# Where VectorE adds up a tile's output in the shared experts' first eight tiles

### What does this kernel compute?

```python
def _experts_mlp(x, g, W1, b1, W2, b2):
    xn = _rmsnorm(x, g)
    h = jnp.einsum('btc,ech->bteh', xn, W1) + b1
    h = jax.nn.gelu(h, approximate=False)
    return jnp.einsum('bteh,ehc->btec', h, W2) + b2
h_s = _experts_mlp(u, g_shared, W1_s, b1_s, W2_s, b2_s).sum(axis=-2)
scores = jax.nn.sigmoid(u @ centroids)
gpk, i_topk = jax.lax.top_k(scores, K)
gk = gpk / scores.sum(axis=-1, keepdims=True)
routed_all = _experts_mlp(u, g_routed, W1_r, b1_r, W2_r, b2_r)
routed_topk = jnp.take_along_axis(routed_all, i_topk[..., None], axis=2)
h_r = (gk[..., None] * routed_topk).sum(axis=-2)
return u + h_s + h_r
```

### Which lines change?

In tiles 1 to 7 VectorE calls `finish_early(t - 1)` after `extra(0)` of the tile's first half instead of before it. Tile 0 has no tile before it, and from tile 8 on the order is as before.

```diff
                 def shared_tile(t, n, extra=None):
                     for u in range(SHARED):
                         hidden(n + u, u, T["scale_s"])
+                        first = isinstance(t, int) and t < SPLIT
                         if u == SHARED - 1:
                             split(t + 1)
-                        elif reached(t, 1):
+                        elif reached(t, 1) and not first:
                             finish_early(t - 1)
                         if extra:
                             extra(u)
+                        if u == 0 and first and t:
+                            finish_early(t - 1)
```

### Where does the old version spend its time?

How to read it: one execution, slowest core, us unless ns; L and a number is a source line. 1 busy time by engine, 2 the same in 40 slices (tenths; PEclk the granted TensorE clock), 3 DMA queues, 4 the chain that set the end, 5 groups by cost and what they waited for, 6 DMA issues and landing times.

```text
span 1788.8 us, 44464 instructions
## 1 busy us (share of the span) xinstructions
PE 1657.4 (93%) x16182; PEld 1367.8 (76%) x16183; DVE 1327.1 (74%) x2636; ACT 832.5 (47%) x1634; POOL 704.6 (39%) x622
## 2 busy tenths in 40 slices
PE   3469997999999999789998999999999999999997
PEld 2447675666667667579997888899999999999886
DVE  2559997999999999779769877555555555555786
ACT  2135553555555555445543666444444444444442
POOL 1177766666676776533104774000000000000476
PEclk9779998999999999889999999999999999999998
DMA  7051020010000000032442765211111111111466
GB/s 216 23 137 54 21 69 20 23 67 22 21 21 39 20 20 20 20 122 85 158 137 85 265 228 172 72 53 47 47 48 52 47 47 47 47 47 53 137 203 178
DMA packets 101205, 142.53 MB, mean 80 GB/s; under 512 B 9720, under 2 KB 87880, under 8 KB 100680
## 3 DMA queue, kind: packets, MB, share of 16 engines
q1 hardware_dynamic: 92392, 118.87, 21.0%
q0 software_dynamic: 7872, 21.51, 3.7%
q10 hardware_dynamic: 832, 0.64, 0.1%
HBM read 87.62 MB, written 53.36 MB: 79 GB/s over the span
## 4 chain that ended last, share of the span: by engine, by line
PE 47%; DVE 4%; issue 2%; POOL 2%; DMA 1%; ACT 0%; POOLq 0%; DVEq 0%; SPq 0%; ACTq 0%
PE f_ps L1396 8%; PE f_ps L1397 7%; PE f_ps L1398 7%; PE f_y L1410 7%; PE f_y L1409 7%; PE f_y L1408 7%; POOL f_arena L1888 2%; PE f_t L1360 1%; DVE f_hl L1582 1%; PE f_logits L1367 1%; DVE f_hh L1580 1%; DMA out_dram<-f_arena 1%; PE f_pairs L1377 1%; DMA f_arena<-y_rows,slot 1%; DVE wr L1101 0%
## 5 line engine op out<-in xcount | busy, mean ns | idle before, releaser
L750 POOL TENSOR_TENSOR wr<-wr,head_of 128x1312 f16<-128x1312 f16 x130 | 305.7, 2371 | 125.7 <-DVE wr L817 118.8
L1489 ACT ACTIVATE f_hf<-f_ps,b1T_r,scale_r 128x256 f32<-128x256 f32 x384 | 196.1, 561 | 303.4 <-PE f_ps L1398 303.4
L1888 POOL DMA_INDIRECT f_arena<-y_rows,slot x82 | 85.6, 1044 | 600.5 <-DMA y_rows<-f_out 570.5
L1489 ACT ACTIVATE f_hf<-f_ps,b1T_s,scale_s 128x256 f32<-128x256 f32 (+1 forms) x336 | 169.1, 556 | 196.1 <-PE f_ps L1398 131.3
L1396 PE MATMUL f_ps<-f_xh,wr 128*128 128x256 f16 x768 | 209.3, 273 | 0.2 <-issue 0.2
L1408 PE MATMUL f_y<-wr,f_hh 128*128 x768 | 209.3, 273 | 0.0
L1398 PE MATMUL f_ps<-f_xh,wr 128*128 128x256 f16 x768 | 209.3, 273 | 0.0
L1410 PE MATMUL f_y<-wr,f_hl 128*128 x768 | 209.3, 273 | 0.0
L1409 PE MATMUL f_y<-wr,f_hh 128*128 x768 | 209.3, 273 | 0.0
L1397 PE MATMUL f_ps<-f_xl,wr 128*128 128x256 f16 x768 | 209.3, 273 | 0.0
L1396 PE MATMUL f_ps<-f_xh,w1s 128*128 128x256 f16 (+1 forms) x672 | 181.9, 273 | 7.1 <-DVE f_xl L1573 7.1
(11 more groups left out here) (287 smaller groups left out, 3788.8 us busy)
## 6 DMA issues: line engine op xcount, KB each, us to landing
f_arena<-in_L_ffn_W_r_dram SPq DMA_DIRECT2D x64, 512.0 KB, 5.0
slot_rows<-wr SPq DMA_DIRECT2D x16, 784.0 KB, 3.7
f_rows<-slot_rows SPq DMA_DIRECT2D x48, 256.0 KB
y_rows<-f_out SPq DMA_DIRECT2D x48, 256.0 KB, 2.2
wr<-in_L_ffn_W_s_dram SPq DMA_DIRECT2D x16, 512.0 KB, 4.5
wr<-in_txt_dram SPq DMA_DIRECT2D x2, 2048.0 KB, 14.1
part_rows<-f_out SPq DMA_DIRECT2D x15, 256.0 KB, 2.2
f_arena<-part_rows SPq DMA_DIRECT2D x15, 256.0 KB, 4.7
```

The costliest lines, as they stand in the source:

```text
L750: last = g.tensor_tensor(kbd[q][:, part], qk[q][:, 1, part].unsqueeze(1).to_broadcast([P, HG, SEQ]), head_of[:].unsqueeze(2).to_broadcast( ...
L1489: last = act.activation(hf[p % 2][:, j2, 0:cols], pair[p][:, j2, 0:cols], ACT.Gelu, bias=bias_of(2 * p + j2), scale=scale[:, 1:2])
L1888: g.indirect_dma_start(y[q][:, b], None, T["y"][:, :], bass.IndirectOffsetOnAxis(ap=T["slot"][:, which, t:t + 1], axis=0), bounds_check=NT ...
```

### How long did it take before?

| what | value |
| --- | --- |
| time, median of 3 | 1788.96 us |
| the profiled execution: its own time / its span | 1790.51 us / 1788.8 us |
| TensorE busy with matmuls | 1657.4 us (93%) |
| VectorE busy | 1327.1 us (74%) |
| ScalarE busy | 832.5 us (47%) |
| GpSimd busy | 704.6 us (39%) |
| share of TensorE / VectorE in the chain that ended last | 47% / 4% |
| mean granted clock of TensorE | 0.971 |

### What was predicted before the run?

TensorE was taken to bound the kernel up to 942 us, with late waits traced to VectorE's idle time. Waits of 3.9 us plus 0.9 us of clock gave 1788.96 - 4.8 = 1784.2 us, range 1782.4 to 1787.3.

### Faster or slower?

New time over old: 0.9978, so close to no change.

| kernel | median | runs | ratio, 95% interval |
| --- | --- | --- | --- |
| before | 1789.89 us (1787.74 to 1792.94) | 15 | 1 |
| after | 1786.5 us (1784.43 to 1787.28) | 15 | 0.9978 (0.9971 to 0.9986) |

A forecast was written before the change was run, and what follows sets the result against it.

The forecast's parts named there:

- Filling idle time brings nothing up to tile 5: Up to 942 us TensorE is busy 26.00 of 26 us, so filling VectorE's idle time before each finish gains nothing.
- the clock's term: Behind TensorE's wait for tile 8's split: granted clock 0.93 costs 1.8 us of 26, of which 0.9 us counted as gain.
- 2.9 us and 1.2 us of idle time pass on to the split, 3.9 us: VectorE, first halves of tiles 6 and 7: filling this idle time brings tile 8's split about 3.9 us earlier.
- TensorE's wait of 0.8 us in tile 7 goes, and about 1 us is left of the 4.1 us for tile 8: TensorE, tiles 7 and 8: the first wait vanishes and the wait for the split shrinks, 3.9 us together.
- The price, a later release of the output's PSUM tile: Tile 7's first half: the finish moves later, yet is done about 2 us before TensorE asks for the tile.
- The prediction's way to a slower kernel: Extra work longer than read: seven downs each wait some 0.6 us for their finish, about 1793 us; slower, chance 0.04.
- The gain lasts to the end, 4.8 us in all: Behind tile 8's split TensorE is the bound again, so the gain stays: 1788.96 - 4.8 = 1784.2 us.

### Why was the prediction right?

**The main cause.** Before, VectorE sat idle for 2.9 us in tile 6's first half and for 1.2 us in tile 7's, each time because the add-up of the last tile's output (the finish) stood next in its queue and TensorE's output wasn't ready, with work ready behind it: the choice of the experts, the start of each expert's slots, and the weights' reductions. VectorE had no other idle time from there to its split of tile 8's input, so these 4.1 us reached that split, for which TensorE waited 4.1 us. With the work in front of the add-up both idle times are zero and tile 8's split stands 198.05 us behind the first one (tile 0's) instead of 201.99. Behind that split the lower clock that had followed the long wait is gone too, another 1.1 us. The kernel's time went from 1789.89 to 1786.5 us. Moving the add-up in tiles 6 and 7 alone brought the whole gain (ratio 0.9967, 0.9955 to 0.998; 242.6 us from the first split to tile 10's, 247.6 before); moving it in tiles 1 to 5 alone brought nothing (1.0001, 0.9992 to 1.001).

**Filling idle time brings nothing up to tile 5: right.** TensorE has no gap there (busy for 135.00 of the 135 us from 795 us to 930). With the finish moved in tiles 1 to 5 alone 14.4 us of VectorE's idle time went and the kernel took as long as before. Of the 21.3 us that stood in front of the eight finishes of this kind only the 4.1 us mattered, and 0.9 us in tile 8, through which the lower clock worked (see the clock's term).

**2.9 us and 1.2 us of idle time pass on to the split, 3.9 us: right, though the sum hides a term.** 3.94 us were measured. The prediction did not say why 3.9 and not 4.1 us. That it is idle time as such which counts, and not an earlier start of the choice, showed when only the weights' reductions were put in front: the idle time fell by 3.2 us and the split came 2.8 us earlier, though the first half of the choice began no earlier and the starts of the slots only 1.0 us. (The second half of the choice and GpSimd's table did begin 2.3 us earlier there, by the idle time filled ahead of them; VectorE waited for GpSimd nowhere on the way to the split.) The term that the prediction didn't have: GpSimd fills its table of slots beside VectorE, and VectorE's instructions there took different times in different traces. Its split of the gelu's result just ahead of tile 8's split took 7.2 us after, 6.8 us before, and 6.3 us with the finish moved in tile 6 alone.

**TensorE's wait of 0.8 us in tile 7 goes, and about 1 us is left of the 4.1 us for tile 8: right.** The first is gone, and 1.2 us were left of the second.

**The clock gives back 0.9 us of the 1.8 us it cost: right in size, by a halving that the prediction didn't work out; 1.1 us was measured.** The time from tile 8's split to tile 10's has two values. It is 45.6 us before, with tiles 1 to 5, and with the reductions alone (45.3 us with tile 6 alone), which all show the lower level behind the wait, and 44.5 to 44.6 us in the four executions that don't: after, its repeat, tiles 6 and 7, and tile 7 alone. On TensorE's own account the clock is 1.7 us and the waits are 3.3 us; a part of what the clock gives back turns into a longer wait for tile 9's split (0.6 us before, 1.3 after), for which the prediction halved the term. So its two terms for TensorE, 3.9 us of waits and 0.9 us of clock, were off in opposite directions, and their sum, 4.8 us, fits better than either: that part is luck. How the lower clock reached VectorE stands in the traces as well: VectorE's finish in tile 8 waited 0.86 or 0.87 us for TensorE's output in the three executions at 45.6 us, 0.48 us in the one at 45.3 us, and not at all in the four others. In before, from VectorE's timeline:

```profile
984.73 0.75 DVE L1590 SCALAR_TENSOR_TENSOR f_out<-f_y,scale_s,wr 128x512 f32<-128x512 f32 x1 [0.87 <-PE f_y L1410]
```

**The price, a later release of the output's PSUM tile, isn't paid: right, with less room than forecast.** In tile 7's first half the finish ended at 958.02 us and TensorE's next work into that tile (down) began at 959.27:

```profile
959.27 0.27 PE L1408 MATMUL f_y<-w2s,f_hh 128*128 128x256 f16 x1
```

That is 1.25 us of slack, where the prediction had about 2. It left out that TensorE would come there earlier too: 1.0 us earlier, most of it the 0.8 us wait in tile 7 that is gone. In tile 1 the slack was as small, 1.2 us; in the other tiles it was 2.3 us or more. With the finish moved in tile 7 alone, VectorE ran later by its idle time in tile 6, and TensorE did wait 0.8 us for the finish. The prediction's way to a slower kernel was such a wait of some 0.6 us in each of seven tiles; after has one in none.

**The gain lasts to the end, 4.8 us in all: right within what could be measured.** The trace gives 5.0 us at tile 10's split, and the same 649 us later, where GpSimd starts to gather rows by DMA. The times gave 3.4 us (2.5 to 5.2), and 4.4 us in the repeat. The forecast 1784.2 us lies 2.3 us under the measured 1786.5; 0.9 us of that is that the kernel before measured 1789.89 us beside it and not the 1788.96 us that the sum started from. The other 1.4 us are open: the last 122 to 125 us, in which rows are gathered, took 124.0 us in the mean of the three profiles with the whole gain and 123.0 us in that of the five others, and scatter by 1.7 us among those five.

The Trainium skill, page "SBUF — State Buffer", section "Who interferes with whom", says that a VectorE instruction with two SBUF inputs contends with a GpSimd instruction that reads SBUF, since the second input comes through a port that both use. The traces agree: the instruction that makes the low half (`f_hl`, two inputs in SBUF) took 0.75 us alone and up to 1.25 us beside GpSimd's table of slots. The one that makes the high half (`f_hh`), with a single input there, lengthened as well, from 0.48 us to as much as 1.14. No run here took GpSimd's work away, so that it is the cause rests on the two happening together.

### What carries over to other kernels?

An in-order engine's wait costs what stands behind it, and only where that engine is the one the others wait for next: look for the late wait (here one of 4.1 us for a split), go back along the engine that caused it to its last idle times, and count those alone. Then ask whether work that is ready stands behind the thing waited for, and how long the thing itself may be put off; here until TensorE needs the output's tile again, 5.5 us after the finish could begin, of which 1.25 us were left. Two idle times in a row on one chain have to be filled together: with the first one filled alone, 2.1 of its 2.9 us came back at the next.

### What did the runs show of the hardware?

The granted clock does not follow the length of the wait alone. Windows around tile 8's split, first of before (wait 4.1 us, ended at 972 us),

```profile
968.00:972.00 4.00, 0.23 (x3) 0.00 (x0) 3.93 (x6) 1.74 (x4) 3.58 (x6) 1.00 0.00 0
972.00:976.00 4.00, 3.63 (x21) 2.65 (x22) 3.76 (x9) 1.02 (x2) 0.14 (x1) 0.64 0.00 0
```

of the kernel with the finish moved in tile 6 alone (3.1 us),

```profile
966.00:970.00 4.00, 0.96 (x9) 0.61 (x7) 3.93 (x7) 1.56 (x4) 3.20 (x5) 0.91 0.00 0
970.00:974.00 4.00, 3.95 (x25) 3.05 (x26) 3.76 (x8) 1.02 (x2) 0.00 (x0) 0.66 0.00 0
```

and of that with it moved in tile 7 alone (2.3 us, and 0.8 us some 6 us earlier):

```profile
966.00:970.00 4.00, 2.70 (x25) 2.17 (x23) 3.93 (x5) 1.51 (x3) 3.61 (x6) 1.00 0.00 0
970.00:974.00 4.00, 3.02 (x28) 2.71 (x29) 3.79 (x9) 1.21 (x3) 1.54 (x4) 1.00 0.00 0
```

With only the weights' reductions in front of the finish the wait was 2.3 us as well, and the clock was 0.57 in the 4 us behind it. So it fell in or behind waits of 4.1, 3.1 and 2.3 us, and stayed up behind another of 2.3 us and behind those of 1.2 us. The fall is short: full clock is back some 3 to 4 us after the wait's end. It is the lower of the two levels, 1.2 GHz instead of 2.4: the matmuls start 0.21 us apart instead of 0.11. Before, it took 1.7 us from TensorE, by windows of 2 us behind the wait (0.46 + 1.00 + 0.26, the missing share of each):

```profile
972.00:974.00 2.00, 1.63 (x11) 1.29 (x12) 1.90 (x5) 0.00 (x0) 0.14 (x1) 0.77 0.00 0
974.00:976.00 2.00, 2.00 (x12) 1.36 (x10) 1.86 (x5) 1.02 (x2) 0.00 (x0) 0.50 0.00 0
976.00:978.00 2.00, 2.00 (x18) 1.69 (x17) 2.00 (x2) 1.02 (x2) 0.00 (x0) 0.87 0.00 0
```

Of the time to tile 10's split it cost about 1.0 us. What decides at 2.3 us these runs don't tell.

The Trainium skill, page "TensorE: Matmul & The Clock Gate", section "What's actually happening", names just two rates, half and full, with nothing between. The trace agrees: the spacings are 0.21 and 0.11 us, and 0.57 or 0.64 are means of stretches in which the rate changed.
